# Masks made in output order, one engine for all normalisations, and maxima split by GpSimd

## What was changed

- The splits of the row maxima that fall outside the opening go to GpSimd as four operations; the sign moves into a constant of the keys.
- ScalarE writes hid and th in the order in which they come. TensorE makes the masks from an identity whose columns are read in permuted order (steps of 16 elements), and VectorE reads hid with steps of 16 elements.
- VectorE normalises all four groups of tiles; ScalarE's four normalising copies are gone.
- bo2 becomes a row of wo2 against a row of ones in th, and the pick takes four operations for one tile and five for two, in place of six.

```diff
@@ attention: split(eng, j, c), called by vector or by gpsimd
-                dve.tensor_scalar(mparts[:, 0, :], most, -1.0, None, ALU.mult).then_inc(max_chain, 1)
-                dve.wait_ge(max_chain, 3 * t + 1)
-                dve.scalar_tensor_tensor(out=mrest[:, :], in0=most, scalar=-1.0, in1=mparts[:, 0, :],
-                                         op0=ALU.mult, op1=ALU.subtract).then_inc(max_chain, 1)
...
+            eng.tensor_copy(mparts[:, 0, :], most).then_inc(max_chain, 1)
+            eng.wait_ge(max_chain, 3 * t + 1)
+            eng.tensor_tensor(mrest[:, :], most, mparts[:, 0, :], ALU.subtract).then_inc(max_chain, 1)
+            eng.wait_ge(max_chain, 3 * t + 2)
+            eng.tensor_copy(mparts[:, 1, :], mrest[:, :]).then_inc(max_chain, 1)
+            eng.wait_ge(max_chain, 3 * t + 3)
+            eng.tensor_tensor(mparts[:, 2, :], mrest[:, :], mparts[:, 1, :], ALU.subtract).then_inc(max_split, 1)
@@ attention, gpsimd: ahead of the step's affine_select
+                    for jc, step in POOL_SPLITS.items():
+                        if step == NST * j + st:
+                            split(pool, *jc)
@@ feed_forward, scalar: keep_hidden
-                        act.activation(in_order(hid[:, e, i - 1, 0:width]), bank, ACT.Identity, bias=bias[:, i - 1:i])\
+                        act.activation(hid[:, e, i - 1, 0:width], bank, ACT.Identity, bias=bias[:, i - 1:i])\
                            .then_inc(h_kept, 1)
...
-            normalize(2)
             keep_hidden(0, (2, 3, 4))
...
-            normalize(3)
             keep_hidden(1, (2, 3, 4))
@@ feed_forward, vector: choose
-                link(dve.tensor_tensor(sums, made, bo2.broadcast_to(shape), ALU.add))
-                link(dve.tensor_reduce(best[:, 0, 0:nt], sums, AX_X, ALU.max))
-                link(dve.tensor_tensor(same, sums, each(0), ALU.is_equal))
-                link(dve.tensor_tensor(sums, same, prio.broadcast_to(shape), ALU.mult))
-                link(dve.tensor_reduce(best[:, 1, 0:nt], sums, AX_X, ALU.max))
-                dve.tensor_tensor(pick(c), sums, each(1), ALU.is_equal).then_inc(picked, 1)
+                link(dve.tensor_reduce(best[:, 0, 0:nt], made, AX_X, ALU.max))
+                for t in range(nt):
+                    ins = dve.scalar_tensor_tensor(out=sc[:, t, :], in0=ps_c[:, t * PATHS:(t + 1) * PATHS],
+                                                   scalar=best[:, 0, t:t + 1], in1=prio, op0=ALU.is_equal, op1=ALU.mult)
+                link(ins)
+                link(dve.tensor_reduce(best[:, 1, 0:nt], ranks, AX_X, ALU.max))
+                dve.tensor_tensor(pick(c), ranks, each(1), ALU.is_equal).then_inc(picked, 1)
@@ feed_forward, vector: mask_hidden
-                        mask = ps_k[0:rows, n % 2, i * nt * P:(i + 1) * nt * P]
-                        ins = dve.tensor_tensor(hm[0:rows, e, m, 0:nt * P], mask, hid[0:rows, e, m, 0:nt * P], ALU.mult)
+                        out = hm[0:rows, e, m, 0:nt * P].rearrange("p (t h l) -> p t h l", h=HD, l=LANES)
+                        mask = ps_k[0:rows, n % 2, i * nt * P:(i + 1) * nt * P].rearrange("p (t h l) -> p t h l", l=LANES, h=HD)
+                        kept = hid[0:rows, e, m, 0:nt * P].rearrange("p (t l h) -> p t h l", l=LANES, h=HD)
+                        ins = dve.tensor_tensor(out, mask, kept, ALU.mult)
@@ feed_forward, vector: the order
             mix(1)
+            normalize(2)
             first_norm(3)
             choose(0)
+            normalize(3)
             mix(2)
@@ feed_forward, tensor: route and masks
-                    last = pe.matmul(ps_c[:, t * PATHS:(t + 1) * PATHS], th[DM:P, c % 2, t * P:(t + 1) * P], wo2[DM:P, :],
+                    last = pe.matmul(ps_c[:, t * PATHS:(t + 1) * PATHS], th[:, c % 2, t * P:(t + 1) * P], wo2[:, :],
                                      start=True, stop=True)
...
-                        last = pe.matmul(to[0:rows, :], marks[:, e, t, m * P:m * P + rows], ident16[:, :], start=True, stop=True)
+                        last = pe.matmul(to[0:rows, :], marks[:, e, t, m * P:m * P + rows],
+                                         ident16[:, :].rearrange("p (l h) -> p h l", h=HD), start=True, stop=True)
```

More of the change, by code:

```diff
@@ L39 @@
 LOWEST = -3.0e38
-TWO_ONES = 1.0019378662109375
+TWO_MINUS_ONES = -1.0058441162109375
 OW = 2 * HD
@@ L80 @@
 FC = FT * P
-DVE_NORMS = 2
 PASSES = [(0, (0,)), (1, (0, 1)), (2, (0, 1)), (3, (0,)), (3, (1,)), (4, (0,))]
@@ L99 @@
 _at = 0
-for _name, _width in (("w1", KC * MC * P), ("w2", MC * D), ("bias", MC), ("wo2", PATHS), ("gb", 2 * D), ("bo2", PATHS),
+for _name, _width in (("w1", KC * MC * P), ("w2", MC * D), ("bias", MC), ("wo2", PATHS), ("gb", 2 * D),
                       ("mixk", 3 * KC), ("prio", PATHS)):
@@ L172, with last_unit_index, pool_splits @@
 ROWS_BEFORE = rows_before_scores()
+def last_unit_index(j, c):
+    return max(i for i, r in enumerate(ROWS) if r[0] == "unit" and r[1] == j and r[3] // CT == c)
+def pool_splits():
+    found = {}
+    for n, rows in enumerate(ROWS_BEFORE):
+        for k in rows:
+            if ROWS[k][0] == "unit" and k == last_unit_index(ROWS[k][1], ROWS[k][3] // CT):
+                found[ROWS[k][1], ROWS[k][3] // CT] = n // QUAD
+    return found
+POOL_SPLITS = pool_splits()
 WIDE_FROM = BANKS * -(-(1 + max(n for n, rows in enumerate(ROWS_BEFORE) if rows)) // BANKS)
@@ L181, in taken_by_vector @@
     return sum(r[0] != "qk" for r in ROWS[:k + 1])
-def last_unit_index(j, c):
-    return max(i for i, r in enumerate(ROWS) if r[0] == "unit" and r[1] == j and r[3] // CT == c)
 def layer(nc, x_t_d, x_rows_d, wqk_d, wv_d, wout_d, ffn_d, const_d, key_ones_d, out_d):
@@ L404, in outputs, with split @@
             return to, ps_o[:, :].rearrange("p (i t l) -> p l t i", t=TILES, l=LANES)
+        def split(eng, j, c):
+            t = CHUNKS * j + c
+            most = mx[:, j % 2, c, :, :].rearrange("p n t -> p (n t)")
+            eng.wait_ge(rows_taken, taken_by_vector(last_unit_index(j, c)))
+            if t:
+                eng.wait_ge(max_turned, t)
+            eng.tensor_copy(mparts[:, 0, :], most).then_inc(max_chain, 1)
[5 more added lines that the diff above has]
+            eng.tensor_tensor(mparts[:, 2, :], mrest[:, :], mparts[:, 1, :], ALU.subtract).then_inc(max_split, 1)
         def score_bank(n):
@@ L704, in row @@
                 j, c = ROWS[k][1], ROWS[k][3] // CT
-                if k == last_unit_index(j, c):
-                    split(j, c)
+                if k == last_unit_index(j, c) and (j, c) not in POOL_SPLITS:
+                    split(dve, j, c)
             def invert(j):
@@ L917, in feed_forward @@
     gb = ffn[:, FIELDS["gb"]].rearrange("p (g d) -> p g d", g=2)
-    bo2 = ffn[:, FIELDS["bo2"]].rearrange("p (o q) -> p o q", o=1)
     mixk = ffn[:, FIELDS["mixk"]].rearrange("p (w k) -> p w k", w=3)
-    prio = ffn[:, FIELDS["prio"]].rearrange("p (o q) -> p o q", o=1)
+    prio = ffn[:, FIELDS["prio"]]
     with ExitStack() as ctx:
@@ L938, in feed_forward @@
         sc = sb("sc", [P, FT, PATHS])
-        eq = sb("eq", [P, FT, PATHS])
         best = sb("best", [P, 2, FT])
@@ L948, in feed_forward @@
         rs_a = sb("rs_a", [P, TILES])
-        nb_a = sb("nb_a", [P, TILES])
         st_b = sb("st_b", [P, FT, 6])
@@ L954, in feed_forward @@
         ve_a = sb("ve_a", [P, TILES])
-        nm_a = sb("nm_a", [P, TILES])
         ve_b = sb("ve_b", [P, FT])
@@ L972, in feed_forward @@
         last_inverted = sem("last_inverted")
-        nm_a_done = sem("nm_a_done")
         centred = sem("centred")
@@ L979, in feed_forward @@
         rs_c_done = sem("rs_c_done")
-        norm_done = sem("norm_done")
         x1_done = sem("x1_done")
@@ L1044, in gpsimd @@
                 pool.wait_ge(ones_made, e + 1)
+            pool.memset(th[0:DM, :, :], 1.0).then_inc(ones_made, 1)
             pool.memset(half[:, :], -0.5).then_inc(half_made, 1)
@@ L1056, in first_norm @@
                 pool.wait_ge(ve_a_done, g + 1)
[L1057 to L1061, removed]
+                pool.tensor_tensor(rs_a[:, tiles], ve_a[:, tiles], half[:, tiles], ALU.pow).then_inc(rs_a_done, 1)
             def add_beta(g):
@@ L1100, in scalar @@
             act.wait_ge(ffn_loaded, 16)
[L1102 to L1109, removed]
             def keep_transposed(g):
@@ L1131, in keep_hidden @@
                     width = FCH[c][1] * P
-                    def in_order(tile):
-                        return tile.rearrange("p (t h l) -> p t l h", h=HD, l=LANES)
-                    bank = ps_h[:, n % 2, 0:width].rearrange("p (t l h) -> p t l h", l=LANES, h=HD)
+                    bank = ps_h[:, n % 2, 0:width]
                     if i == 0:
@@ L1140, in keep_hidden @@
                             act.wait_ge(hm_done, masks_before(c - 1))
-                        act.activation(in_order(th[DM:P, e, 0:width]), bank[DM:P], ACT.Tanh, bias=bias[DM:P, LAST:MC])\
```

(24 more changed lines are left out.)

## The computation

```python
x = layernorm(x + attention(x))                        # 16 heads of 16, causal
m = k[0] * x[t-1] + k[1] * x[t] + k[2] * x[t+1]        # mix of neighbouring tokens
h = einsum('bsd,pdm->bspm', m, W1) + b1                # nine paths of 64 values
paths = einsum('bspm,pmd->bspd', h, W2) + b2
idx = argmax(tanh(m @ Wo1 + bo1) @ Wo2 + bo2)          # one path for each token
y = layernorm(x + paths[idx]) * gamma + beta
out = layernorm(x + y)
```

## The kernel as it stood

| what | value |
|---|---|
| median of 3 runs | 232.23 us (232.17 to 234.01) |
| the profiled execution's own time | 232.54 us |
| its span on the slowest core | 230.8 us (cores: 227.0 to 230.8) |
| busy TensorE, VectorE, ScalarE, GpSimd | 198.0, 159.2, 134.0, 76.2 us |
| shares of the chain that ended last: PE, DVE, ACT | 44%, 24%, 14% |
| 172.0 to 191.4 us: busy PE, DVE, ACT | 16.12, 12.87, 17.81 us |
| 191.4 to 210.0 us: busy PE, DVE, ACT | 18.57, 13.15, 10.77 us |
| 210.0 to 230.8 us: busy PE, DVE, ACT | 10.77, 16.79, 6.40 us |

### Profiler output for the unedited kernel

How to read it: one execution, slowest core, us unless ns; L and a number is a source line. 1 busy time by engine, 2 the same in 40 slices (tenths; PEclk the granted TensorE clock), 3 DMA queues, 4 the chain that set the end, 5 groups by cost and what they waited for, 6 DMA issues and landing times.

```text
span 230.8 us, 3576 instructions; the slowest of 8 cores (227.0 to 230.8 us)
## 1 busy us (share of the span) xinstructions
PE 198.0 (86%) x1161; PEld 98.1 (43%) x1165; DVE 159.2 (69%) x459; ACT 134.0 (58%) x285; POOL 76.2 (33%) x120
## 2 busy tenths in 40 slices
PE   6576997888899999899998999899888898998940
PEld 6122662333232333233433332322335677887830
DVE  3036598886978696887868885016698359587994
ACT  0242321536477677777788678799119987575321
POOL 1042190332908113025440245317645311113142
PEclk9778899999999999999999999999999999999996
DMA  5924196220652752010011100321200000001012
GB/s 75 228 73 142 45 241 152 60 77 1 183 139 74 251 229 46 13 47 4 0 33 27 48 0 3 53 67 30 46 1 1 0 3 0 23 3 47 0 45 68
DMA packets 14604, 14.88 MB, mean 64 GB/s; under 512 B 4903, under 2 KB 12423, under 8 KB 14327
## 3 DMA queue, kind: packets, MB, share of 16 engines
q1 hardware_dynamic: 12929, 12.68, 20.3%
q0 software_dynamic: 736, 1.41, 2.5%
q10 hardware_dynamic: 921, 0.57, 1.2%
HBM read 5.80 MB, written 1.15 MB: 30 GB/s over the span
## 4 chain that ended last, share of the span: by engine, by line
PE 44%; DVE 24%; ACT 14%; DMA 5%; issue 4%; SPq 3%; POOL 3%; ACTq 0%; POOLq 0%; DVEq 0%
PE ps_o L845 13%; DVE shown L667 13%; PE ps_m L812 8%; PE ps_s L866 8%; ACT probs L630 5%; PE ps_h L1410 4%; DMA x_t<-x_t_d 4%; PE ps_o L761 3%; SPq L358 2%; PE ps_t L1447 2%; PE ps_y L1447 2%; ACT x_t L1114 2%; ACT mixa L1124 1%; ACT hid L1146 1%; DVE hm L1290 1%
## 5 line engine op out<-in xcount | busy, mean ns | idle before, releaser
L630 ACT ACTIVATE probs<-ps_s 128x512 f32<-128x512 f32 (+3 forms) x171 | 77.1, 511 | 28.7 <-PE ps_s L866 27.5
L667 DVE CUSTOM_DVE_ANT_0 shown<-ps_m,causal 128x640 bf16<-128x640 f32 (+3 forms) x96 | 80.7, 886 | 18.7 <-PE ps_m L812 18.5
L812 PE MATMUL ps_m<-ks,qs 96*128 96x512 bf16 (+3 forms) x192 | 45.8, 326 | 7.7 <-DVE mx L667 5.2
L866 PE MATMUL ps_s<-qs,ks 99*128 99x512 bf16 (+3 forms) x171 | 47.3, 331 | 0.9 <-ACT probs L630 0.7
L554 POOL TENSOR_SCALAR_AFFINE_SELECT probs<-probs 128x512 f32<-128x512 f32 x32 | 20.4, 637 | 75.0 <-ACT probs L630 75.0
L845 PE MATMUL ps_o<-probs,vq 128*32 128x512 f32 (+3 forms) x384 | 40.7, 497 | 2.7 <-ACT probs L630 1.2
L866 PEld LDWEIGHTS ps_s<-qs,ks 99*128 99x128 bf16 x171 | 15.1, 97 | 40.3 <-ACT probs L630 28.7
L812 PEld LDWEIGHTS ps_m<-ks,qs 96*128 96x128 bf16 x192 | 16.4, 98 | 25.2 <-DVE mx L667 14.1
L1410 PE MATMUL ps_h<-xm,ffn_weights 128*128 128x256 f32 (+1 forms) x100 | 21.5, 348 | 1.2 <-ACT hid L1146 0.8
L1410 PEld LDWEIGHTS ps_h<-xm,ffn_weights 128*128 128x128 f32 x100 | 15.7, 190 | 3.9 <-issue 2.0
L1146 ACT ACTIVATE hid<-ps_h,ffn_weights 128x256 f32<-128x256 f32 (+1 forms) x20 | 12.0, 620 | 5.9 <-PE ps_h L1410 5.9
(11 more groups left out here) (117 smaller groups left out, 261.9 us busy)
## 6 DMA issues: line engine op xcount, KB each, us to landing
ffn_weights<-ffn_d SPq DMA_DIRECT2D x1, 1555.0 KB, 10.3
qs<-parts SPq DMA_DIRECT2D x12, 128.0 KB, 2.5
ks<-parts SPq DMA_DIRECT2D x12, 128.0 KB, 2.5
x_t<-x_t_d SPq DMA_DIRECT2D x4, 256.0 KB, 8.6
x_rows<-x_rows_d SPq DMA_DIRECT2D x1, 1024.0 KB, 7.3
qs<-parts SPq DMA_DIRECT2D x14, 64.0 KB, 3.5
ks<-parts SPq DMA_DIRECT2D x14, 64.0 KB, 2.1
heads_in<-o_sb SPq DMA_DIRECT2D x12, 64.0 KB, 2.5
```

Of the source, the lines that this page charges most:

```text
L630: act.activation(probs[:, (NST * j + st) % PB, h, 0:width], score_bank(n)[:, 0:width], ACT.Exp, scale=SCALE)\
L667: taken = dve.tensor_tensor_reduce(out=shown[:, k % 2, i * CHUNK:i * CHUNK + width], in0=unit[:, i * CHUNK:i * CHUNK + width], in1=causal[ ...
L812: return pe.matmul(out, qs[0:TROWS, c, j * QUAD + h, q], ks[0:TROWS, kc, j * QUAD + h, 0:wide], start=start, stop=stop)
L866: pe.matmul(score_bank(n)[:, 0:width], ks[0:MROWS, kt // CT, j * QUAD + h, kt % CT * P:(kt % CT + 1) * P], qs[0:MROWS, c, j * QUAD + h, of ...
```

## On the chip

The edit cost 1.4% of the run time.

The changed kernel takes 236.90 us (median of 4 runs) against 232.63 us for the kernel before (4 runs). The ratio is 1.0139, with a 95% interval of 1.009 to 1.0188: it is slower. Runs in which a whole die stood at a lower clock, or that lay over 1.5% above the fastest, are left out of every ratio here (two of these four, which leaves 235.27 and 236.94 us), so that a median can stand a little apart from its ratio.

What follows compares the result with a forecast made beforehand. Three bounds in turn: attention with TensorE waiting on VectorE's row maxima, the feed-forward on ScalarE then TensorE, VectorE's closing chain. -1.5 - 1.5 - 0.4 + 1.0 = -2.4 us gives 229.8 us, range 226.8 to 233.2 us.

Steps and rivals of the forecast that it cites:

- the allowance for the strides: VectorE's strided read of hid and TensorE's read of the permuted identity in the feed-forward: 1.0 us added for both.
- the stretch that TensorE fills: Feed-forward from 191.4 to 210 us, TensorE busy 18.57 of 18.60 us: keeps its length, only starts earlier.
- the prediction's worst case of 234 us: Both strided reads at half rate: masks add 1.5 us to TensorE's stretch, products 2 us to the tail; GpSimd's splits give nothing.
- The sum of the gains: Attention -1.5 us, the feed-forward's opening -1.5 us and the shorter pick in the tail -0.4 us, before the strides.
- attention: Up to about 165 us: moving most splits to GpSimd gives back about 1.5 us of TensorE's 5.2 us wait.
- the feed-forward's opening: From 172 to 191.4 us, ScalarE nearly full: about 4 us less ScalarE work shortens the stretch by only 1.5 us.
- The tail: VectorE's closing chain of small steps: the pick loses one or two of six 0.18 us steps per chunk, saving 0.4 us.
- that order: In the feed-forward's opening the first pick stands behind a normalisation on VectorE; hidden products follow at TensorE's pace.

## Review

### Why the prediction was wrong

The prediction was 229.8 us, 2.4 us faster, with a range of 226.8 to 233.2 us; the kernel is slower by 1.39% and took 236.9 us, outside the range. The main cause is one operand: the masks' moving operand, an identity whose columns TensorE reads with a step of 16 bfloat16 elements. With that identity laid out densely, and nothing else altered, the changed kernel took 231.75 us and was level with the kernel before (a ratio of 0.9971 in place of 1.0139, 3.9 us of 232.36; 3.8 us core by core). With the step alone put into the kernel before, that kernel rose by 2.15%, or 5.0 us (4.5 us core by core).

**The step that failed** is the allowance for the strides: 1.0 us for TensorE and VectorE together, with the remark that nothing shown prices them. They cost 6.0 us from the first score to the last result (190.7 us, less 184.7 us with both reads made dense in a kernel that leaves out the exchange of the token order): 3.8 us go with the dense identity, and 2.2 us more with the dense read of hid. One mask product of 128 columns went from 0.055 to 0.235 us. Twenty of them lie in the stretch that TensorE fills, at 0.18 us more each: 3.6 us of work, of which 2.9 us show in the length of that stretch (18.63 to 21.55 us). The idea that both reads might run at half rate, the prediction's worst case of 234 us, was the right mechanism. It added 1.5 us for about 26 mask products on that stretch, 0.058 us each, which is about the 0.055 us that one took back to back; so it started from the right price, but its factor of two was too small, as TensorE's read ran at less than a quarter of its rate, and the products there are twenty. VectorE's product of mask and hid, on the other hand, slowed by a factor of 1.5 and not 2.

The Trainium skill, on the page SBUF — State Buffer, in the section Specifications (TRN2), says that the memory has lines of 16 bytes, needs at least two hits per line for full bandwidth, and that each cross to a new line pays a penalty. The identity's step is 32 bytes and that of hid 64 bytes, so that every element lies in another such line; the traces agree in direction, with 0.235 against 0.055 us on TensorE and 0.54 against 0.36 us (6.5 / 12 and 4.3 / 12) on VectorE.

**The sum of the gains was close, in part by luck.** The prediction had counted -1.5 us in attention, -1.5 us in the feed-forward's opening and -0.4 us in the pick, -3.4 us in all. With both strides removed the kernel needs 184.7 us from the first score to the last result, where before it needed 188.0: -3.3 us. The parts fall otherwise, and two that came out too small are made up by a stretch that was to stay as it is.

- Attention: predicted -1.5 us for the splits on GpSimd; the stretch went from 122.4 to 120.7 us, -1.7 us (-1.5 and -1.6 us in the two kernels with dense reads), and TensorE's wait for the row maxima from 5.2 to 3.3 us. No run put the splits alone back on VectorE, so that this is read from the traces and not shown by a run; nothing else in attention was changed in its order.
- The feed-forward's opening: predicted -1.5 us. With both reads dense it went from 20.4 to 19.3 us, -1.1 us; in the changed kernel only -0.4 us, since the first masks are slow there too.
- The stretch that TensorE fills: predicted to keep its length. With both reads dense it shortened from 18.6 to 18.2 us; in the changed kernel it grew to 21.6 us on a core whose clock stayed up.
- The tail: predicted -0.4 us by the shorter pick. With both reads dense it is as before, 18.0 us, so this gain is not there; in the changed kernel it is 19.9 us.

**What was not foreseen** is the clock. TensorE now waits 1.43 to 1.46 us for the second chunk's tanh, where it waited 0.55 to 0.57 us before. On core 1 its hidden products end 0.5 us earlier after the first route (4.6 us in place of 5.0): before, it waited 0.22 and 0.46 us there for ScalarE's hid, and these waits are gone. And the second route begins 0.4 us later after the first (6.0 us in place of 5.6): the tanh stands behind the spreading of the first pick's marks, and the pick behind a normalisation on VectorE. The prediction had seen that order, but not what follows. On four of eight cores the clock fell to 0.50 after the wait and 1.5 us were lost; the time is that of the slowest core, so four cores are enough. With the wait filled by products no core's clock fell there, and the ratio was 1.0083 in place of 1.0139. Their intervals overlap, so that this share is not sized well by the times; with the clock up on all cores the kernel still needs 190.8 to 191.2 us in place of 188.0. The clock is the smaller part.

**The two strides share one path.** With hid dense but the identity strided the kernel gained almost nothing (236.50 us; 0.6 to 1.0 us on cores whose clock stayed up), because VectorE then waited for masks. With the identity dense first, the same edit gave 2.2 us. A cost that hides behind a larger one can't be priced until the larger one is gone.

### What to carry to other kernels

An access pattern that moves a permutation "for free" from one engine's write into another's read can move it to an engine with another price for it. Here ScalarE's scattered write of hid cost 0.23 us per copy over a dense one (8.4 and 5.6 us for twelve), and TensorE's scattered read 0.18 us more for each of forty small products, twenty of them in the stretch that was already full. A permuted constant should be laid out once in its final order; here one small copy by GpSimd took back the whole loss. Where no row prices an access pattern, the range should hold a factor of the size seen here (4.3 on TensorE, 1.5 on VectorE) on the instructions that use it, counted back to back and not by the mean of a pipelined one.

### What the runs showed of the hardware

- A bfloat16 moving operand of 128 columns, read with a step of 32 bytes, took 0.235 us per product, against 0.055 us dense, at a granted clock of 1.00 in both. The result was the same whether the rest of the change was there or not: 8.7 us for 32 products in both kernels.
- VectorE's product of a mask in PSUM and hid in SBUF, 128x256 in fp32, took 0.54 us with hid read in steps of 64 bytes and 0.36 us dense (4.3 us for twelve with both reads dense, as before).
- The same wait of TensorE, 1.43 to 1.46 us, was followed by a clock of 0.50 for a moment on 4 of 8 cores of the changed kernel, on 5 of 8 with only hid dense, on none with the dense identity and on 1 of 8 with both dense, in one profiled execution each. Filled with products down to 0.39 us, it was followed by none. So with the identity strided it fell on 9 of 16 cores after the same wait, and with the identity dense on 1 of 16. The length of the wait is not all: in the kernel before with the strided identity alone, the clock of one core fell twice, to 0.55 and 0.52 in stretches of 2 us, and the wait for the tanh ahead of the first fall was 0.67 us. Why some cores fall and others, with the same instructions, do not, stays open.
